# Chunk inversion for groups 1 to 3 carried out inside the recurrence of a gated delta-rule layer

## What was changed

`solve_chunks` goes. Its work moves into `recur`: group 0 is inverted ahead of the tiles, all on VectorE; groups 1 to 3 are inverted in 14 parts, one part per tile, parts 0 to 5 (decay rows, factors, the scaled lower triangle) on VectorE and parts 6 to 13 (the column steps of the elimination) on GpSimd. The column steps are split into two halves of the heads. There is one buffer each for chunk products and record, not two; the record is stored in two pieces; records are loaded 5 tiles ahead, not 7; `y_sb` has one buffer. All engines but TensorE run the tiles without a loop. KAV goes from 3 to 1, which puts four more of a tile's eight key masks on ScalarE.

```diff
+class Unrolled(Skew):
+    def run(self, iteration, first, peel, end):
+        for k in range(first, end):
             iteration(Step(0, k, self.unroll))
...
-def solve_chunks(nc, bias, c, d):
...
-def recur(nc, c, d):
+def recur(nc, bias, c, d):
...
-        y_sb = sb("y_sb", [P, 2, HPQ, B, QUAD])
+        y_sb = sb("y_sb", [P, HPQ, B, QUAD])
-        end_decay = sb("end_decay", [P, TILES, B * HPQ])
+        end_decay = sb("end_decay", [P, 2, GROUP, B * HPQ])
+        kk_qk = sb("kk_qk", [P, 2, C, H, C])
+        decay = sb("decay", [P, 3, H, C])
+        record = sb("record", [P, C, REC])
+        prod = sb("prod", [P, 2, (H // 2) * area])
...
-        KAV = 3
-        FIRST, PEEL, END = -7, 4, TILES
+        KAV = 1
+        FIRST, PEEL, END = -5, 4, TILES
+        PARTS, LEAD = 14, 5
...
         def _(sp):
-            sk = Skew(sp, TILES, 4)
+            sk = Unrolled(sp, TILES, 4)
             sp.wait_ge(s["clear_end"], 1)
             sp.wait_ge(s["clear_y"], 1)
+            def load_group(g):
+                if g > 0:
+                    sp.wait_ge(s["kk_free"], g)
+                rows = slice(g * P, (g + 1) * P)
+                sp.dma_start(kk_qk[:].rearrange("p a t h i -> p (a t h i)"),
+                             d["gram"].rearrange("c (b r) f -> (c b) (r f)", b=B)[rows]).then_inc(s["kk_in"], 16)
...
             def load(t):
+                if t.j % GROUP == 0:
+                    sp.wait_ge(s["att_out"], 16 * (t.j // GROUP + 1))
+                    sp.wait_ge(s["inv_out"], 16 * (t.j // GROUP + 1))
...
             def iteration(t):
-                sk.do(load, t.plus(7))
+                sk.do(load, t.plus(LEAD))
+                if t.j + LEAD < TILES and (t.j + LEAD) % GROUP == 0:
+                    load_end((t.j + LEAD) // GROUP)
                 sk.do(store, t.plus(-1))
                 sk.do(spread_y, t.plus(2))
-
+                if t.j % GROUP == 2 and t.j // GROUP + 2 < GROUPS:
+                    load_group(t.j // GROUP + 2)
+            load_group(0)
+            load_group(1)
...
             def copy_y(t):                                  # ScalarE
                 act.wait_ge(s["y"], t.j + 1)
-                at_least(act, s[f"ybd{t.p}"], t.half * 16 * NQ)
+                u = t.plus(-1)
+                at_least(act, s[f"ybd{u.p}"], (u.half + 1) * 16 * NQ)
...
+            def store_inv(g):
+                act.wait_ge(s["inv_ready"], g + 1)
...
+                act.dma_start(rec[:, :, 0:H * C], record[:, :, 0:H * C]).then_inc(s["inv_out"], 16)
+            gate_values(0)
+            store_att(0)
+            store_inv(0)
             def iteration(t):
...
                 sk.do(copy_y, t.plus(2))
+                g, part = (t.j + LEAD) // GROUP + 1, (t.j + LEAD) % GROUP
+                if g < GROUPS and part == 0:
+                    gate_values(g)
+                if g < GROUPS and part == 6:
+                    store_att(g)
+                if g < GROUPS and part == PARTS:
+                    store_inv(g)
...
+            ROW = (0, 6, 10, 13, C + 1)                     # VectorE
+            COL = (1, 4, 6, 7, 8, 9, 10, 12, C - 1)
+            def invert(g, part):
+                if part == 0:
+                    begin(g)
+                elif part < 5:
+                    decays(g, ROW[part - 1], ROW[part])
+                    if part == 4:
+                        factors(g)
+                elif part == 5:
+                    lower(g)
+                else:
+                    eliminate(g, COL[part - 6], COL[part - 5])
+            for part in range(PARTS):
+                invert(0, part)
             def iteration(t):
+                g, part = (t.j + LEAD) // GROUP + 1, (t.j + LEAD) % GROUP
                 sk.do(spread_ka, t.plus(3))
+                if g < GROUPS and part < 6:
+                    invert(g, part)
                 sk.do(lambda u: next_state(u, 0), t)
                 sk.do(lambda u: next_state(u, 1), t)
                 sk.do(carry, t.plus(1))
...
         def _(pool):
+            pool.memset(record[:], 0.0).then_inc(s["blank"], 1)
             pool.memset(ybd[:], 0.0).then_inc(s["clear_y"], 1)
...
+            def eliminate(g, first, end):
+                if first == 1:
+                    pool.wait_ge(s["lower"], g)
+                for i in range(first, end):
+                    nt, n = C - 1 - i, H // 2
+                    part = prod[:, :, 0:n * i * nt].rearrange("p u (j h t) -> p u j h t", j=i, h=n)
+                    for u in range(2):
+                        hs = slice(u * n, (u + 1) * n)
+                        if half_done[u]:
+                            pool.wait_ge(s["products"], half_done[u])
+                        half_done[u] = step(pool.tensor_tensor(
+                            part[:, u], inv[:, i, hs, i + 1:C].unsqueeze(1).broadcast_to([P, i, n, nt]),
+                            inv[:, 0:i, hs, i].unsqueeze(3).broadcast_to([P, i, n, nt]), ALU.mult))
+                    for u in range(2):
+                        hs = slice(u * n, (u + 1) * n)
+                        pool.wait_ge(s["products"], half_done[u])
+                        half_done[u] = step(pool.tensor_tensor(inv[:, 0:i, hs, i + 1:C], inv[:, 0:i, hs, i + 1:C], part[:, u], ALU.add))
+                if end == C - 1:
+                    pool.wait_ge(s["products"], half_done[1])
+                    pool.nop().then_inc(s["inv_ready"], 1)
...
             def iteration(t):
                 sk.do(token_scale, t.plus(4))
                 sk.do(query_scale, t.plus(3))
+                g, part = (t.j + LEAD) // GROUP + 1, (t.j + LEAD) % GROUP
+                if g < GROUPS and 6 <= part < PARTS:
+                    eliminate(g, COL[part - 6], COL[part - 5])
```

More of the change, by code:

```diff
@@ L108, in run @@
         for k in range(stop, end):
+            iteration(Step(0, k, self.unroll))
+class Unrolled(Skew):
+    def run(self, iteration, first, peel, end):
+        for k in range(first, end):
             iteration(Step(0, k, self.unroll))
@@ L1036, in _ @@
             sk.run(lambda t: sk.do(spread1, t.plus(-2)), -1, 6, TILES + 3)
-def solve_chunks(nc, bias, c, d):
[L1041 to L1161, removed]
-        @block.gpsimd
-        def _(pool):
-            pool.memset(record[:], 0.0).then_inc(s["blank"], 1)
@@ L1192, in recur @@
         tmp = sb("tmp", [P, B, HPQ, HD])
-        end_decay = sb("end_decay", [P, TILES, B * HPQ])
+        end_decay = sb("end_decay", [P, 2, GROUP, B * HPQ])
+        kk_qk = sb("kk_qk", [P, 2, C, H, C])
+        ab = sb("ab", [P, C, 2 * H])
+        ab_bias = sb("bias", [P, 2 * H])
+        gates = sb("gates", [P, C, 2 * H])
+        neg_b = sb("neg_b", [P, C, H])
+        decay = sb("decay", [P, 3, H, C])
+        record = sb("record", [P, C, REC])
+        area = max(i * (C - 1 - i) for i in range(C))
+        prod = sb("prod", [P, 2, (H // 2) * area])
+        chunk_end = sb("chunk_end", [P, H])
+        kk, qk = kk_qk[:, 0], kk_qk[:, 1]
+        inv = record[:, :, 0:H * C].rearrange("p j (h t) -> p j h t", h=H)
+        att = record[:, :, INV_COLS:INV_COLS + H * C].rearrange("p i (h t) -> p i h t", h=H)
+        from_k, from_start, to_end, of_v = (record[:, :, H * C + n * H:H * C + (n + 1) * H] for n in range(4))
+        of_q = record[:, :, REC - H:REC]
+        alpha, beta = gates[:, :, 0:H], gates[:, :, H:2 * H]
         ps_wwt = pb("ps_wwt", [P, ROWS, 2, HPQ * HR])
@@ L1198, in recur @@
         ps_s4 = ps_s[:].rearrange("p b (q n e) -> p b q n e", q=NQ, n=2)
-        names = ["in0", "in1", "in2", "in3", "clear", "clear_end", "clear_y", "end", "tmp", "kv", "kd", "gq", "tbd", "begun", "chunk_begun", "spread_begun", "kab_v",
+        names = ["in0", "in1", "in2", "in3", "clear", "clear_end", "clear_y", "tmp", "kv", "kd", "gq", "tbd", "begun", "chunk_begun", "spread_begun", "kab_v",
                  "kab_s", "w", "wsb", "wt", "wu", "y", "ysb", "ybd0", "ybd1", "seq0", "seq1", "ss0", "ss1",
-                 "st0", "st1", "s0", "s1", "o0", "o1", "out0", "out1"]
+                 "st0", "st1", "s0", "s1", "o0", "o1", "out0", "out1",
+                 "end0", "end1", "bias", "blank", "kk_in", "kk_free", "biased", "gates", "inverse", "lower", "products", "att_ready", "inv_ready",
+                 "att_out", "inv_out", "end_out"]
         s = {n: ctx.semaphore("c_" + n) for n in names}
@@ L1211, in _, with load_end @@
         def _(sp):
-            sk = Skew(sp, TILES, 4)
+            sk = Unrolled(sp, TILES, 4)
             sp.wait_ge(s["clear_end"], 1)
             sp.wait_ge(s["clear_y"], 1)
-            for q in range(NQ):
-                sp.dma_start(end_decay[q * QUAD:q * QUAD + HD],
-                             d["end"][q].partition_broadcast(HD)).then_inc(s["end"], 16)
+            sp.dma_start(ab_bias[:], bias.partition_broadcast(P)).then_inc(s["bias"], 16)
+            def load_group(g):
[4 more added lines that the diff above has]
```

(152 more changed lines are left out.)

## The program it belongs to

```python
alpha = sigmoid(x @ Wa + ba); beta = sigmoid(x @ Wb + bb)
def step(state, inp):
    q_t, k_t, v_t, a_t, b_t = inp
    pred = einsum('bhde,bhd->bhe', state, k_t)
    error = v_t - pred
    update = einsum('bhe,bhd->bhde', b_t[..., None] * error, k_t)
    state = a_t[..., None, None] * state + update
    out = einsum('bhde,bhd->bhe', state, q_t)
    return (state, out)
_, ys = lax.scan(step, state0, (qt, kt, vt, at, bt))
```

## Where the time went without the edit

| what | value |
|---|---|
| time, median of 3 runs | 1900.75 us (1898.43 to 1901.57) |
| the profiled execution, its own time / its span | 1908.21 us / 1906.5 us |
| busy in the span: PE, DVE, ACT, POOL | 1209.0, 1300.5, 908.6, 565.1 us |
| load of one group's chunk products, 4096 KB, issue to landing | median 18.5 us |
| store of one group's records, 4736 KB, issue to landing | median 19.2 us |

### Its profile

How to read it: one execution, slowest core, us unless ns; L and a number is a source line. 1 busy time by engine, 2 the same in 40 slices (tenths; PEclk the granted TensorE clock), 3 DMA queues, 4 the chain that set the end, 5 groups by cost and what they waited for, 6 DMA issues and landing times. The chain is left out here.

```text
span 1906.5 us, 60399 instructions
## 1 busy us (share of the span) xinstructions
PE 1209.0 (63%) x20196; PEld 1004.5 (53%) x20197; DVE 1300.5 (68%) x3084; ACT 908.6 (48%) x2228; POOL 565.1 (30%) x728
## 2 busy tenths in 40 slices
PE   0068885078888887100007999999997991488870
PEld 0057774067777776000005677777775881377760
DVE  1646665379999998499946677777772565566663
ACT  0357764056666665000004566666664453477760
POOL 0722223423333333400014333333330125322216
PEclk9999998599999999555557999999998995699995
DMA  7911112534444444435236677777765997411115
GB/s 254 272 57 50 52 52 76 155 120 164 157 157 165 159 163 158 201 153 232 108 129 189 176 197 201 196 202 197 205 181 124 291 317 241 124 51 50 50 48 176
DMA packets 194012, 297.85 MB, mean 156 GB/s; under 512 B 39122, under 2 KB 141138, under 8 KB 192338
## 3 DMA queue, kind: packets, MB, share of 16 engines
q1 hardware_dynamic: 180498, 256.54, 43.9%
q10 hardware_dynamic: 7296, 23.63, 3.1%
q0 software_dynamic: 6144, 16.79, 3.0%
HBM read 147.40 MB, written 122.19 MB: 141 GB/s over the span
## 5 line engine op out<-in xcount | busy, mean ns | idle before, releaser
L1032 POOL TENSOR_TENSOR a_kbd<-a_kqt,const_mask_sb 128x1024 f32<-128x1024 f32 x64 | 125.8, 1965 | 283.8 <-ACT a_kqt L936 283.8
L1275 PE MATMUL c_ps_wwt<-c_tbd,c_kv 64*32 64x64 f32 x4096 | 56.6, 228 | 236.3 <-DVE c_tbd L1416 231.9
L1275 PEld LDWEIGHTS c_ps_wwt<-c_tbd,c_kv 64*32 64x32 f32 x4096 | 45.8, 107 | 250.5 <-issue 250.5
L1009 DVE TENSOR_TENSOR a_kbd<-a_kqt,const_mask_sb 128x1024 f32<-128x1024 f32 x64 | 147.4, 2304 | 9.6 <-ACT a_kqt L936 9.6
L1313 PE MATMUL c_ps_s<-c_ybd,c_state 128*16 128x128 f32 x4096 | 127.9, 277 | 16.7 <-issue 14.3
L642 DVE TENSOR_TENSOR fe_h_hl<-fe_psh,fe_h_hl 128x512 fp32r<-128x512 f32 x160 | 110.3, 692 | 30.9 <-ACT fe_h_hl L584 27.6
L1313 PEld LDWEIGHTS c_ps_s<-c_ybd,c_state 128*16 128x16 f32 x4096 | 108.6, 98 | 32.8 <-issue 31.3
L1439 DVE TENSOR_TENSOR c_state<-c_ps_st,c_tmp 128x256 f32<-128x256 f32 x128 | 53.2, 424 | 101.5 <-PE c_ps_st L1320 100.6
L1465 POOL TENSOR_TENSOR c_kv<-c_qkv_in,c_rec_in 128x256 f32<-128x256 f32 x128 | 78.4, 633 | 146.8 <-PE c_ps_wwt L1275 134.9
L1301 PE MATMUL c_ps_y<-c_kabd,c_wu 64*32 64x128 f32 x4096 | 118.3, 287 | 1.3 <-issue 1.3
L485 PE MATMUL fe_psx<-const_ident_sb,fe_xs 128*128 128x128 f32 x160 | 32.4, 286 | 136.7 <-DMA fe_xs<-slot_rows 136.7
(11 more groups left out here) (176 smaller groups left out, 3698.0 us busy)
## 6 DMA issues: line engine op xcount, KB each, us to landing
c_ybd<-c_y_sb SPq DMA_DIRECT2D x256, 128.0 KB, 2.3
c_qkv_in<-projections SPq DMA_DIRECT2D x64, 384.0 KB, 3.1
records<-b_record ACTq DMA_DIRECT2D x4, 4736.0 KB, 19.2
c_rec_in<-records SPq DMA_DIRECT2D x64, 296.0 KB, 3.3
projections<-a_proj SPq DMA_DIRECT2D x64, 256.0 KB, 2.7
projections<-a_tok SPq DMA_DIRECT2D x64, 256.0 KB, 2.1
chunk_products<-a_gram SPq DMA_DIRECT2D x64, 256.0 KB, 2.2
b_kk_qk<-chunk_products SPq DMA_DIRECT2D x4, 4096.0 KB, 18.5
```

The source lines that it names most:

```text
L1009: dve.tensor_tensor(kbd[:, t.p, 0].rearrange("p h (b t) -> p h b t", b=B), kqt[:, t.p, 0:B, 0].unsqueeze(1).broadcast_to([P, HALF, B, C]), ...
L1032: pool.tensor_tensor(kbd[:, t.p, 1].rearrange("p h (b t) -> p h b t", b=B), kqt[:, t.p, B:2 * B, 0].unsqueeze(1).broadcast_to([P, HALF, B, ...
L1275: last = pe.matmul(ps_w[q * QUAD:(q + 1) * QUAD, r, m], kv[rows, t.p, h], tbd[rows, t.p, :, h], start=True, stop=True)
```

## Measured

New time over old: 0.9735, so faster.

The changed kernel takes 1851.79 us (median of 4 runs, 1843.98 to 1855.5) against 1901.16 us before, measured beside it: a ratio of 0.9735, 95% interval 0.9699 to 0.977. It is faster by 49 us; the forecast was 91 us faster, and the time lies 2 us above the forecast's range.

What follows compares the result with a forecast made beforehand. The prediction took the inversion stage as bound by VectorE alone and the recurrence by TensorE (96% busy). A start about 129 us earlier, less about 38 us coming back, left 91 us saved: 1810 us, range 1780 to 1850.

Steps and rivals of the forecast that it cites:

- The start of the recurrence: Head of the kernel: 206 us before the first spread shrink to 77 us, so the recurrence starts about 129 us earlier.
- GpSimd's column steps: Inversion inside the recurrence: 56 operations of 0.79 us, 44 us per group against 33 us free; 5 us per group counted.
- The transfers: Recurrence: 4 MB loads share a queue with y transfers; with VectorE's lump 5 us per group, and 8 us in the ramp.
- the ramp: Ramp: 8 us more come back, on top of 5 us per group for VectorE's lump and the 4 MB loads.
- VectorE's lumps: Recurrence: rows and factors fit in freed VectorE time, but a lump of up to 7 us sits ahead of the state update.
- The masks moved to ScalarE: Recurrence: two masks of each kind moved to ScalarE free VectorE time for rows and factors, 20 us in six tiles.
- The strongest way to slower: Recurrence: GpSimd broadcasts over twice the estimate, slowing VectorE, add over 45 us per group: about 1925 us; slower, chance 0.05.

## Afterwards

### Why the prediction had the direction right and the gain twice too large

**The main cause.** The change saves 49 us because the recurrence starts 133 us earlier (first product of state and decay on VectorE at 886.2 us, not 1019.0) and then takes 77 us longer. Of these 77 us, 60 lie in nine of the 63 steps from tile to tile. In them a record store of 2 or 2.7 MB, or the 4 MB load of a group's products, filled the 16 DMA engines (share above 0.9). In eight of the nine the y transfer, small and needed by TensorE's state product, held that product up: from its first issue to the product's start it was 11 to 15 us, where it takes some 4 us to land otherwise. With the record stores of groups 1 to 3 cut to one row in 16 the kernel took 1825 us, with the group loads cut too 1803 us, against 1854 us for the changed kernel (by its ratio, as the kernel before took 1905 us beside these runs), and the delay in the nine tiles fell from 60.1 to 2.8 us. With all work and all bytes kept, but the first record store (2.7 MB) sent in eight pieces over eight tiles, it took 1837 us.

**The start of the recurrence: right.** The forecast was a start 129 us earlier, as the sum of 18 us of later start of group 0, 45 us for its inversion, 10 us of store and 4 us of load. Measured: group 0 began at 809.6 us, 14 us later than before; inverse and store took until the load of tile 0 at 859.7; the first spread came at 864.0, where it had come at 1001.5, 137 us earlier. The first product of state and decay came 133 us earlier: it starts right behind a part of group 1 on VectorE, which does such parts in the first tiles.

**GpSimd's column steps: about right, and not the limit.** The forecast had 44 us for a group, 33 us of free time for it, and 5 us of it on the path. They took 50.6 us a group (76.4 + 75.3 us for the three groups together), 0.9 us for each of the 56 operations. Left out, they gave back 11 to 12 us for all three groups, against 15 in the forecast. That it came out under 15 may be in part the stalls' doing, as GpSimd worked on while TensorE stood. With the stores and loads cut, the 52 steps outside those nine, and outside the two with the longest VectorE work, are 16.9 us longer in sum than before; with the column steps left out and the transfers kept they are 1.9 us shorter. So an estimate of the column steps' price without the stalls is 19 us. Some 4 of these are a wait for GpSimd's scaled tokens at tile 42. VectorE's masks beside them went from 375 to 698 ns, which the forecast left out, and which cost nothing that can be told apart from these 12 us. The Trainium skill says in GPSIMD Engine Reference, section "Specifications", that GpSimd shares its SBUF interfaces with VectorE, with contention for VectorE instructions in a 2-port perf mode or with two SBUF inputs. The 698 ns with column steps against 375 ns without agree with a shared interface; no row here shows the mode in which the masks ran.

**The transfers: this step failed.** The forecast had one term of 5 us per group for the 4 MB loads, which share a queue with the y transfers, together with the lumps of VectorE (the inversion's rows and factors, which VectorE does in one piece ahead of the state update), and 8 us more in the ramp: 23 us for both. They cost 67.6 us: 60.1 for the transfers and 7.5 for the lumps (tiles 15 and 31). Two things were missing. First, the record stores of groups 1 to 3 had no term at all in the forecast, and no reason was given for that. They go out on ScalarE's queue, but fill the same 16 DMA engines, and cost more than the loads: 41 us at their six tiles, against 19 at the loads' three. The steady stretch of the kernel before already showed a DMA share of 0.73, and a whole record store landed in 19.2 us. Its timeline has the issue of a y transfer's four parts and the state product that needs them:

```profile
1207.17 2.42 SPq L1237 DMA_DIRECT2D c_ybd<-c_y_sb  x4
...
1212.73 1.94 PE L1313 MATMUL c_ps_s<-c_ybd,c_state 128*16 128x128 f32 x64
```

The trace has the last part's landing at 1211.32 us, so the slack is 1.4 us. A store that fills the engines for over 10 us had to use that up. Second, the price of a stall is more than the wait: at tile 35 TensorE stood for 6.7 us, the clock was then at its 1.2 GHz level (0.51 granted), and the 64 state products took 3.6 us and not 1.9, 1.7 us more. At the eight tiles together this is some 13 of the 60 us.

**VectorE's lumps: right in kind.** The rows and factors ahead of the state update did show where they were largest, 3.2 and 4.3 us: they fall where group 2 and group 3 do their longest rows and factors.

**The masks moved to ScalarE** neither cost nor gained on their own: in tiles 44 to 61, where no inversion runs, the steps are those of before within 0.2 us nearly everywhere, with ScalarE at 79% and VectorE at 44%.

**The strongest way to slower** (GpSimd over twice its estimate, 1925 us) did not come about: GpSimd was 15% over it. Its 1925 us don't follow from its own terms either: three groups of 45 us less 129 us give 1907, and with the other 5 us per group and 8 us of ramp 1930.

Not tried: `y_sb` with two buffers. TensorE and ScalarE were released by y's landing at the same instant, so the missing buffer can't have been what stopped TensorE at tile 35. Nor did it cost anything at the next tile, where the y transfer went out at 1203.27 us and its product began at 1210.73, with 7.5 us for a transfer of some 4. For the other tiles this is not shown. The second record store was not split either.

### What to carry to other kernels

When work moves under a running pipeline, its transfers move too: put each transfer of megabytes beside the pipeline's small transfers that something waits for, take the DMA share of that stretch (0.73 here), and compare the time the burst fills the engines (over 10 us) with the slack of the small one (1.4 us), whichever engine issues either. Sending a burst piece by piece, one per tile, (17 us back here, with the same bytes) costs a few lines. And a chain that takes back more than expected is best read tile by tile against the kernel before: nine of 63 steps held 78% of the loss, and what had been issued just ahead of them pointed at the cause, which the runs with these transfers cut then showed.

### What the runs showed of the hardware

- A small transfer on one queue suffers from a large one on another: a y transfer of four parts of 128 KB, which takes some 4 us from first issue to last landing (2.3 us for a single part), took 13 us while a 2.7 MB store had 55% of the 16 engines.
- After a stall of 6.7 us TensorE's granted clock was 0.51 (the 1.2 GHz level) over the next 4 us, and a block of 64 matmuls took 3.61 us, not 1.94.
- A 128x256 mask on VectorE took 698 ns beside two-input products on GpSimd, and 375 ns with those left out.
- Removing one stall can uncover another: with the stores cut, TensorE's longest wait for GpSimd's tokens grew from 1.8 to 3.9 us.
